# Building a graph's dense adjacency with narrow one-hots: low 7 bits of the source against a combined key

## The diff under test

The source index is split: its low 7 bits become one one-hot of 128 columns, and its high part (12 blocks), the edge type and the destination become one key. VectorE writes, per tile, that one-hot, a one-hot of the key over 16 destinations x 2 types x 12 blocks (384 columns), and two weighted ones over 16 x 12 (192 columns): one of f32 words, each of two bf16 parts, and one bf16 of the third part. TensorE multiplies them in one matmul of 384 columns and three of 192. The three weight parts add up in PSUM, so GpSimd's two additions per window go away, and all edges are the sum of the two types, added once per block of 128 destinations on VectorE. Keys are kept relative to a range of 4 windows and moved on by ScalarE once in 4 windows. A step has 3 tiles in place of 4, the PSUM ring has 3 windows in place of 2, ScalarE evicts a window in two instructions that write runs of 16, and all 96 windows are unrolled (the loop of 4 groups is gone). The basis chunks are the same transfers.

```diff
-STEP = 4
+STEP = 3
-NPART = 6
+TW = W * 2 * NT
+AWW = W * NT
+REL = 4
+RING = 3
...
-        onehot_s = lay(STEP * N, F16, "p (k s) -> p k s", k=STEP)
-        onehot_d = lay(STEP * NPART * W, BF16, "p (k v w) -> p k v w", k=STEP, v=NPART)
+        onehot_s = lay(STEP * P, F16, "p (k s) -> p k s", k=STEP)
+        onehot_t = lay(STEP * TW, F16, "p (k c) -> p k c", k=STEP)
+        onehot_w = lay(STEP * AWW, F32, "p (k c) -> p k c", k=STEP)
+        onehot_w16 = onehot_w.rearrange("p k c -> p (k c)").bitcast(BF16).rearrange("p (k c h) -> p k h c", k=STEP, h=2)
+        onehot_l = lay(STEP * AWW, BF16, "p (k c) -> p k c", k=STEP)
...
 GpSimd
-            with pool.Fori(0, NB) as g:
-                for u in range(GB):
...
-                    pool.tensor_tensor(wsum[:, b, :, :], part[0], part[1], ALU.add).then_inc(wsum_ready[b], 1)
...
-                    pool.tensor_tensor(aw_stage[:, s % 2, :, W * (u % 8):W * (u % 8) + W],
-                                       wsum[:, b, :, :], part[2], ALU.add).then_inc(wparts_free[b], 1)
...
 VectorE
-            with dve.Fori(0, NB) as g:
...
-                            dve.tensor_scalar(onehot_s[:, k, :], iota_s, ecol[:, 0, bass.ds(t, 1)], None, ALU.is_equal)
-                            dve.scalar_tensor_tensor(
-                                onehot_d[:, k, :, :], iota_s[:, bass.ds(w * W, W)].unsqueeze(1).broadcast_to([P, NPART, W]),
-                                ecol[:, 1, bass.ds(t, 1)], vals[:, bass.ds(t, 1), :].rearrange("p o v -> p (o v)").unsqueeze(2).broadcast_to([P, NPART, W]),
-                                ALU.is_equal, ALU.mult).then_inc(onehot_ready[k], 1)
+            def sum_types(s):
+
+                for k in range(RING):
+                    dve.wait_ge(*evicted(PER * s + PER - 1 - k))
+                dve.tensor_tensor(adj[:, 0, :, P * s:P * s + P], typed[:, s % 2, 0, :, :], typed[:, s % 2, 1, :, :], ALU.add).then_inc(typed_summed, 1)
...
+            for w in range(NW):
...
+                with dve.Fori(0, steps) as q:
+                    for k in range(STEP):
...
+                        dve.wait_ge(onehot_free[k], before + q + 1)
+                        dve.tensor_scalar(onehot_s[:, k, :], iota_s[:, 0:P], ecol[:, 0, bass.ds(t, 1)], None, ALU.is_equal)
+                        dve.tensor_scalar(onehot_t[:, k, :], iota_s[:, TW * u:TW * u + TW], krel[:, n % 2, 0, bass.ds(t, 1)], None, ALU.is_equal)
+                        for pairs, weight in ((onehot_w, wpair), (onehot_l, wlast)):
+                            x = dve.tensor_scalar(pairs[:, k, :], iota_s[:, AWW * u:AWW * u + AWW], krel[:, n % 2, 1, bass.ds(t, 1)],
+                                                  weight[:, bass.ds(t, 1)], ALU.is_equal, ALU.mult)
+                        x.then_inc(onehot_ready[k], 1)
+                if w >= PER and w % PER == RING:
+                    sum_types(w // PER - 1)
...
 ScalarE
-                    act.activation(adj[:, 0, :, bass.ds(w * W, W)], win[b][:, :, 0:W], ACT.Copy)
...
-                    act.activation(typed[:, s % 2, :, :, W * (u % 8):W * (u % 8) + W].rearrange("p m j d -> p j m d"),
-                                   win[b][:, :, W:3 * W].rearrange("p j (m d) -> p j m d", m=2), ACT.Copy)
...
-                    act.activation(wparts[:, b, :, :], win[b][:, :, 3 * W:6 * W], ACT.Copy).then_inc(win_free[b], 1)
...
+            def move_keys(n):
+
+                act.wait_ge(krel_ready, n)
+                for a, by in ((0, REL * TW), (1, REL * AWW)):
+                    x = act.activation(krel[:, n % 2, a, :], krel[:, (n - 1) % 2, a, :], ACT.Copy, bias=float(-by))
+                x.then_inc(krel_ready, 1)
...
+                act.activation(typed[:, s % 2, :, :, W * u:W * u + W],
+                               win[b][:, 0, 0:TW].rearrange("p (d m j) -> p m j d", d=W, m=2), ACT.Copy)
+                act.activation(aw_stage[:, s % 2, :, W * u:W * u + W],
+                               win[b][:, 1, 0:AWW].rearrange("p (d j) -> p j d", d=W), ACT.Copy).then_inc(win_free[b], 1)
+                if w % REL == REL - 1 and w // REL + 2 < NW // REL:
+                    move_keys(w // REL + 2)
...
 TensorE
-            with pe.Fori(0, NB) as g:
...
-                            for j in range(NT):
-                                x = pe.matmul(win[b][:, j, 0:NPART * W], onehot_s[:, k, P * j:P * j + P],
-                                              onehot_d[:, k, :, :].rearrange("p v w -> p (v w)"), start=False, stop=True, skip_group_check=True)
...
+                        pe.matmul(win[b][:, 0, 0:TW], onehot_s[:, k, :], onehot_t[:, k, :], start=False, stop=True, skip_group_check=True)
+                        for weighted in (onehot_w16[:, k, 1, :], onehot_w16[:, k, 0, :], onehot_l[:, k, :]):
+                            x = pe.matmul(win[b][:, 1, 0:AWW], onehot_s[:, k, :], weighted, start=False, stop=True, skip_group_check=True)
+                        x.then_inc(onehot_free[k], 1)
```

More of the change, by code:

```diff
@@ L142, in program @@
         ecol = lay(4 * EC, F32, "p (a t) -> p a t", a=4)
-        wrem = lay(2 * EC, F32, "p (a t) -> p a t", a=2)
-        vals = lay(EC * NPART, BF16, "p (t v) -> p t v", v=NPART)
-        iota_s = lay(N, F16)
-        onehot_s = lay(STEP * N, F16, "p (k s) -> p k s", k=STEP)
-        onehot_d = lay(STEP * NPART * W, BF16, "p (k v w) -> p k v w", k=STEP, v=NPART)
+        wpair = lay(EC, F32)
+        wpair16 = wpair.bitcast(BF16).rearrange("p (t h) -> p h t", h=2)
+        wlast = lay(EC, F32)
+        krel = lay(2 * 2 * EC, F32, "p (b a t) -> p b a t", b=2, a=2)
+        iota_s = lay(REL * TW, F16)
+        onehot_s = lay(STEP * P, F16, "p (k s) -> p k s", k=STEP)
[3 more added lines that the diff above has]
+        onehot_l = lay(STEP * AWW, BF16, "p (k c) -> p k c", k=STEP)
         basis = [flat[:, 0:4 * D * 2].bitcast(F32), lay(4 * D, F32)]
@@ L172, in program @@
         ecol_ps = sem("ecol_ps")
+        keys_ready = sem("keys_ready")
         span_ready = sem("span_ready")
@@ L179, in program @@
         onehot_free = [sem(f"onehot_free{k}") for k in range(STEP)]
-        win_free = [sem(f"win_free{b}") for b in range(2)]
-        wparts_free = [sem(f"wparts_free{b}") for b in range(2)]
-        wsum_ready = [sem(f"wsum_ready{b}") for b in range(2)]
+        krel_ready = sem("krel_ready")
+        win_free = [sem(f"win_free{b}") for b in range(RING)]
+        typed_summed = sem("typed_summed")
         row_out = sem("row_out")
@@ L224, in program @@
         block = ctx.enter_context(nc.Block())
[L225 to L232, removed]
-        for u in range(GB):
-            here = []
[L235 to L239, removed]
+        BLOCKS = N // P
+        PER = P // W
+        CH = 2 * 32
+        side, by_window = [], {u: [] for u in range(NW)}
+        for u in range(NW):
+            here = []
+            s, q = u // PER - 1, u % PER
+            if s >= 0 and 1 <= q <= 3:
+                here += [("turn", s, 2 * (q - 1)), ("turn", s, 2 * (q - 1) + 1)]
+            if u == NW - 1:
+                here += [("turn", BLOCKS - 1, n) for n in range(6)]
             if u % 3 != 2:
@@ L245, in program, with evicted, staged_again, side_copied @@
                 side.append(what)
-        NS = len(side)
-        assert NS % 2 == 0
         lot_of = {what: n for n, what in enumerate(side)}
[L250 to L263, removed]
+        def evicted(w):
+            return win_free[w % RING], w // RING + 2
+        def staged_again(s):
+            return lot_of[("turn", s - 2, 5)] + 1
+        def side_copied(n):
+            return n + 3
+        win = [psum[:, 2 * b:2 * b + 2, :] for b in range(RING)]
         bases = [ins[f"L1_gnn_basis{l + 1}"].rearrange("b (j i) o -> (b j) (i o)", j=4) for l in range(2)]
@@ L287, in _, with load_chunk @@
                                      allow_slow_non_contiguous=True).then_inc(weights["att"], 16)
[L289 to L304, removed]
+            def load_chunk(n):
+                l, c = n // (CH // 2), n % (CH // 2)
+                sp.dma_start(basis[n % 2][0:120, :], bases[l][:, c * (4 * D):(c + 1) * (4 * D)]).then_inc(basis_in[n % 2], 16)
             sp.wait_ge(ecol_ps, 1)
             sp.wait_ge(span_ready, 4)
[L309 to L313, removed]
+            load_chunk(0)
+            load_chunk(1)
+            for n in range(CH):
+                l, c = n // (CH // 2), n % (CH // 2)
+                lot = lot_of[("basis", l, c)]
+                if n + 2 < CH:
+                    sp.wait_ge(side_ps, lot + 1)
+                    load_chunk(n + 2)
+                sp.wait_ge(side_out, side_copied(lot))
+                for q in range(4):
+                    sp.dma_start(combs[l][q, :, c, :], ua[32 * q:32 * q + 8, n % 2, :]).then_inc(comb_out[n % 2], 16)
             sp.wait_ge(row_out, 16 * (NT + 1))
@@ L468, in _ @@
                 pool.sem_inc(comb_out[k], 64)
-                pool.sem_inc(win_free[k], 1)
-                pool.sem_inc(wparts_free[k], 1)
```

(153 more changed lines are left out.)

15 lines of the change are left out of this document (6 added, 9 removed).

## The program it belongs to

```python
edge_index = jnp.stack([src, dst])
x = _layernorm(x + _L0_gnn_ref(x, ..., src, dst, ...))             # neigh = segment_sum(h1[src], dst)
x = _layernorm(x + _L1_gnn_ref(x, edge_index, edge_type_2, ...))   # messages by edge type 0 or 1, w = einsum('rb,bio->rio', att, basis)
x = _layernorm(x + _L2_gnn_ref(x, edge_index, ...))                # 5 times: agg = segment_sum(h[src], dst)
x = _layernorm(x + _L3_gnn_ref(x, ..., edge_index, edge_weight))   # messages times edge_weight
```

## Where the time went without the edit

| what | value |
|---|---|
| time, median of 3 (lowest, highest) | 2145.6 us (2144.73, 2150.99) |
| the profiled execution: its own time / its span | 2144.63 / 2142.8 us |
| mean granted TensorE clock | 0.962 |
| TensorE busy, share of the span | 1952.1 us, 91% |
| VectorE busy | 903.6 us, 42% |
| ScalarE busy | 668.2 us, 31% |
| GpSimd busy | 164.2 us, 8% |
| first and last start of the source one-hot (L588) | 30.2 and 457.6 us |

### One profiled run, no edit

The page is one execution under the profiler, slowest core; times in us unless marked ns, Lnnn a source line. Parts: engine busy times, 40 slices in busy tenths (PEclk is TensorE's granted clock), DMA queues, the critical chain, the costliest instruction groups (busy, mean ns, idle before and its releaser), DMA issues.

```text
span 2142.8 us, 32809 instructions
## 1 busy us (share of the span) xinstructions
PE 1952.1 (91%) x11716; PEld 996.0 (46%) x11729; DVE 903.6 (42%) x1780; ACT 668.2 (31%) x1256; POOL 164.2 (8%) x215
## 2 busy tenths in 40 slices
PE   4878787867999998999999999999999999987998
PEld 3656565654433343444444444444444444433443
DVE  6969696952421116210011222245353535386022
ACT  1545444442466604211111100023232323265100
POOL 2424242420000000000000000000000000000000
PEclk9999998987999996999999999999999999998999
DMA  4868686858010005210000110250000000011011
GB/s 104 195 159 197 158 195 153 191 166 301 1 35 0 1 1 172 93 40 1 1 20 1 39 40 31 91 252 6 20 1 25 1 25 1 15 54 64 10 51 48
DMA packets 47436, 158.30 MB, mean 74 GB/s; under 512 B 9316, under 2 KB 11260, under 8 KB 38816
## 3 DMA queue, kind: packets, MB, share of 16 engines
q1 hardware_dynamic: 42880, 142.28, 23.2%
q10 hardware_dynamic: 4384, 13.78, 1.8%
HBM read 120.38 MB, written 35.65 MB: 73 GB/s over the span
## 4 chain that ended last, share of the span: by engine, by line
PE 78%; DVE 7%; issue 5%; DVEq 4%; ACT 3%; DMA 1%; another core or an unknown queue 1%; POOL 0%; ACTq 0%; POOLq 0%
PE psum L1195 28%; PE psum L1181 27%; PE psum L1413 6%; PE psum L1129 5%; PE psum L1264 2%; PE psum L1317 2%; DVE hs L589 2%; PE psum L1095 2%; DVE hs L588 2%; PE psum L1364 2%; DVEq L588 1%; ACT adj L882 1%; DVEq L589 1%; DVEq L575 1%
## 5 line engine op out<-in xcount | busy, mean ns | idle before, releaser
L1195 PE MATMUL psum<-hs,adj 128*128 128x512 f16 x2880 | 643.1, 380 | 0.8 <-DVE hs L693 0.8
L1181 PE MATMUL psum<-wb,xt 128*128 128x512 f32 x1152 | 508.3, 599 | 15.5 <-DVE hs L821 13.4
L1195 PEld LDWEIGHTS psum<-hs,adj 128*128 128x128 f16 x2880 | 280.1, 98 | 354.0 <-issue 37.3
L1181 PEld LDWEIGHTS psum<-wb,xt 128*128 128x128 f32 x1152 | 218.2, 192 | 283.7 <-issue 281.6
L588 DVE TENSOR_SCALAR hs<-hs 128x1536 f16<-128x1536 f16 x384 | 241.2, 628 | 80.1 <-PE psum L1129 48.5
L1129 PE MATMUL psum<-hs 128*128 128x96 bf16 x4608 | 233.8, 210 | 22.2 <-DVE hs L589 18.3
L1129 PEld LDWEIGHTS psum<-hs 128*128 128x128 f16 x4608 | 209.4, 100 | 37.3 <-DVE hs L589 26.9
L589 DVE SCALAR_TENSOR_TENSOR hs<-hs 128x96 bf16 x384 | 166.5, 434 | 0.0
L967 ACT ACTIVATE adj<-hs,pbias 128x512 f32<-128x512 f32 x216 | 134.5, 707 | 86.1 <-PE psum L1264 86.1
L1000 ACT ACTIVATE ua<-ua 128x512 f32<-128x512 f32 x60 | 37.9, 631 | 335.3 <-DVE ua L835 187.6
L772 DVE TENSOR_TENSOR vt<-psum,adj 128x512 f32<-128x512 f32 x24 | 16.6, 692 | 271.9 <-PE psum L1181 271.9
(11 more groups left out here) (211 smaller groups left out, 1599.5 us busy)
## 6 DMA issues: line engine op xcount, KB each, us to landing
hs<-in_L_gnn_basis SPq DMA_DIRECT2D x64, 960.0 KB, 7.6
aw_scratch<-xt ACTq DMA_DIRECT2D x12, 768.0 KB, 4.4
adj<-aw_scratch SPq DMA_DIRECT2D x1, 9216.0 KB, 38.1
x_scratch<-adj SPq DMA_DIRECT2D x24, 256.0 KB, 2.1
hs<-x_scratch SPq DMA_DIRECT2D x24, 256.0 KB, 2.6
ts_scratch<-adj SPq DMA_DIRECT2D x1, 4608.0 KB, 17.9
as_scratch<-adj SPq DMA_DIRECT2D x1, 4608.0 KB, 29.3
adj<-ts_scratch SPq DMA_DIRECT2D x1, 4608.0 KB, 13.9
```

What stands on the lines that cost most here:

```text
L1181: x = pe.matmul(psum[:, bank, :], xt[:, i, k, :], w[:, k, :], start=first and k == 0, stop=last and k == 3)
L1195: x = pe.matmul(psum[:, i % 2 + (4 * half if own else 0), :], adj[:, m, j, P * i:P * i + P], hs[:, t, half, j, :], start=n == 1 or (own an ...
```

## Expected

VectorE was taken to set the build's pace, busy 36 of 40 us, TensorE close behind at 34 us. From 2143 us, 40 + 40 = 80 us off, less some 10 us for basis transfers; forecast 2076 us, range 2040 to 2115.

## On the chip

The edit saved 2.4% of the run time.

The changed kernel took 2095.86 us (median of four, 2094.93 to 2097.11) against 2148.3 us for the kernel before, again a median of four: a ratio of 0.9757, 95% interval 0.9737 to 0.9777, 52 us less. The profiled execution has a span of 2094.7 us; the mean granted clock is 0.961 against 0.962 before.

What follows compares the result with a forecast made beforehand.

Steps and rivals of the forecast that it cites:

- The turns between groups: In the build, straight code drops VectorE's waits of 9.54 and 3.73 us at each of three turns, about 40 us.
- The tiles: In the build, 335 narrow tiles replace 384 wide ones: 347 against 387 us, with type sums and key waits, so 40 us.
- The transfers: Basis transfers, already 82% of DMA time, are asked for sooner by a faster build: some 10 us given back.
- What a tile costs: On VectorE, four narrow writes per tile cost an estimated 0.8 to 0.9 us, plus 0.15 us of waits.
- TensorE's smaller work: In the build, a tile's 12 matmuls become 4 with 960 columns, no longer than before; no saving counted.
- The slower rival: VectorE's four scalar writes cost 1.3 us a tile; build 450 us, kernel 2168 us; chance of slower 0.04.

## Looking back

### Why the prediction was right in its time, and where its sum was wrong

Forecast was 2076 us, range 2040 to 2115 us, faster; measured were 2095.86 us. The sum was 40 us for the turns between the groups of windows and 40 us for cheaper and fewer tiles, less 10 us for the basis transfers. Measured were 52 us. The time lies inside the wide range, 20 us above its forecast, because one of the three terms was far too large.

**The main cause is the straight code.** With its 96 windows unrolled in place of a hardware loop of 4 groups of 24, and nothing else changed, the kernel before took 2100.89 us, a ratio of 0.9771 (0.9749 to 0.9792), 46 us less. The whole change gave 0.9757. Two changed parameters, unrolled windows and steps of 3 tiles with the wide one-hots kept, gave 2091.34 us (0.9731, interval 0.9693 to 0.9768), no slower than the whole change.

**The turns between groups: the size right, a little small, the mechanism told in part.** The prediction took 9.54 us of idle VectorE and 3.73 us behind it at each of three turns, about 40 us. Unrolling alone gave 46 us. But at a turn VectorE's pause was not what ended last, as the kernel before shows at its first turn (start us, duration us, then what; in brackets the idle time ahead and what ended it):

```profile
131.53 1.56 PE L1104 MATMUL psum<-ident,wb 128*128 128x128 f16 x16 [2.88 <-POOL xt L484]
...
135.70 1.22 PE L1107 MATMUL psum<-ident,xt 128*128 128x128 f32 x8 [0.21 <-ACT adj L882]
...
139.55 0.31 DVE L589 SCALAR_TENSOR_TENSOR hs<-hs 128x96 bf16 x1
...
141.71 0.24 PE L1124 MATMUL psum<-hs 128*128 128x2 bf16 x3 [4.79 <-issue]
...
142.04 3.84 PE L1129 MATMUL psum<-hs 128*128 128x96 bf16 x48
```

TensorE had done the old group's one-hots at 128.66 us. It waited for GpSimd's additions, transposed the last block in six side lots up to 136.92 us, stood 4.79 us for nothing shown (5.02 and 4.46 us at the other turns), and began the new group at 141.71 us. VectorE had four tiles ready by 139.86 us, so its own 9.54 us (9.28 us at the other two) were hidden behind this. The first window behind a turn then took TensorE 3.84, 3.56 and 4.02 us for 48 matmuls, against 2.20 us for the next: the granted clock was 0.55 from 141.70 to 146.00 us, so for most of that stretch at the lower of its two levels, 1.2 GHz, and 1.00 behind it. ScalarE loaded its table again at each turn (1.28 us, 4 loads in the build before, 1 when unrolled). Unrolling removes the branch and also spreads the six side lots over later windows; how the 46 us divide between the two was not tried. The trace names no releaser for the pauses of VectorE and TensorE. The Trainium skill, Runtime: NRT & Kernel Launch, section Instruction fetch mechanics, says that a taken branch to a target outside the instruction pages held at the time forces a fetch before execution goes on; the trace agrees in that these pauses of VectorE came at the loop's branch alone and left with it (28.1 us to none), but no row shows a fetch.

**The tiles: the step that failed.** The prediction had 335 narrow tiles at 0.8 to 0.9 us and 0.15 us of waits each, and 12 us of sums and key waits, 347 us, against 384 wide ones at 1.0 us, 387 us, and put the term at 40 us. The 387 us were right (385.4 us). The 347 us, with the 10 us for transfers 357 us, were 376.2 us. The count came out lower, 318, but the tiles took 301 us in place of some 285 us (335 at 0.85 us), as one took 0.95 us in the mean, and the waits 65 us in place of 60 us (50 and the 10 for transfers). In device time the term measured 5 us: unrolled and with the wide one-hots in steps of 4 the kernel took 2100.89 us, and the changed one 2095.86 us. Both pay for their transfers, so these 5 us stand against 40 less 10 us, and their intervals overlap (0.9749 to 0.9792 and 0.9737 to 0.9777): it may be nothing. The times of the builds in the traces, 385.4 us (first to last start, 384 wide tiles, unrolled) and 376.2 us (318 narrow tiles, the changed kernel), show where it went. The unrolled kernel's trace is of an execution of 2111.35 us, 10 us above its median, so the rows show what the time turned into and not the exact gain:

| VectorE, us | unrolled, wide, steps of 4 | changed kernel |
|---|---|---|
| idle before tiles, without the first tile's 2.1 | 34.8 | 64.8 |
| sums of the two types (11 within the build, 0.95 each) | none | 10.5 |
| rest, the tiles | 350.6 (0.91 each) | 300.9 (0.95 each) |
| build | 385.4 | 376.2 |

Of the 50 us less work on tiles, 30 us were given back as waits and 10 us as sums. The waits have two sources.

- *At the start of a window*, 32.5 us in 67 pieces. Between two windows VectorE's sequencer loads a word (305 ns) and unpacks it (211 ns). That the wait belongs to the narrow form is shown: with the same steps of 3 and the basis transfers at a quarter of their bytes in both, the wide form waits 5.7 us there and the narrow one 33.5 us. Steps of 4 hide part of it: 14.7 us. Why the narrow form exposes the set-up is open. It is not that its sequencer runs less far ahead: the last register operation before a tile's first one-hot starts 0.9 us (narrow) and 1.0 us (wide) ahead of it with steps of 3, and 1.5 and 1.4 us with steps of 4, at the last tile of each build.
- *For TensorE*, 32.3 us, part of it behind the basis transfers that TensorE needs for its side lots. With those at a quarter of their bytes the changed kernel took 2083.56 us, 12 us less, and VectorE's waits for TensorE fell to 23.4 us.

**The transfers: about right.** The term was 10 us; with a quarter of the bytes per basis transfer the changed kernel took 12 us less. In the kernel before, with three pauses in the build, TensorE did not wait for them; in the changed kernel it waits 15.2 us. The wide form, unrolled and in steps of 3, gained 21 us from the same light transfers.

**What a tile costs: more than the 0.8 to 0.9 us forecast.** Streamed columns fell from 1632 to 896, yet four instructions took 0.93 us where two took 0.76 us undisturbed. The wide tile lost time to GpSimd: its 96-column instruction took 0.31 us or 0.65 us beside GpSimd's additions, 0.434 us in the mean, and the tile 0.91 us. So the narrow form won GpSimd's silence and paid it back in fixed costs: 0.91 against 0.95 us. The Trainium skill, SBUF — State Buffer, section SBUF: two separate sides, describes the ports that VectorE and GpSimd share as an exclusive lock, held for a whole instruction; the trace agrees, with two durations, 0.30 to 0.32 us for 240 of the 384 instructions and 0.64 to 0.65 us for the other 144, and none between.

**TensorE's smaller work bought nothing.** The prediction expected TensorE's work on a tile to be no longer than before and gave it no term. Its 12 matmuls of a tile became 4, yet in the unrolled build with steps of 3 the changed kernel (2095.86 us) is not faster than the wide one (2091.34 us; the intervals overlap), and with the light transfers it is 13 us slower (2083.56 against 2070.4 us, intervals apart). VectorE's time in these two builds (355.3 and 368.1 us from the first to the last tile's start) shows where the 13 us lie: idle it is alike in both, 56.6 us (wide) and 57.0 us (narrow), as what the narrow form waits more at windows' starts it waits less for TensorE; the tiles are 298.7 and 300.6 us; and the sums of the two types, 10.5 us, come on top in the narrow one. That a narrow form without these sums would be as fast is an inference from these rows. TensorE's clock goes the same way: with light transfers it was granted 0.96 (narrow) against 1.00 (wide) from 60 to 380 us, and the same 512 matmuls of the basis matrices kept it busy 72.9 against 69.1 us; how much of the 13 us this is was not tried.

**The slower rival did not come.** The prediction's way to a slower kernel was that VectorE's four writes of a tile cost 1.3 us. Their durations add up to 1.26 us, but from start to start the tile took 0.93 us, since each instruction starts about 0.08 us before the one ahead of it ends.

The four kernels with full transfers and straight code form a square: wide 2100.89 and 2091.34 us (steps of 4 and 3), narrow 2104.87 and 2095.86 us. Steps of 3 give 9 us in either form, with intervals that just overlap; the narrow form costs about 4 us in either (less than these intervals can tell apart from none). In the loop of groups, with the wide form, steps of 3 gave 20 us.

Open is what makes the 3 us behind the build. From the last tile's start to the end the traced executions took 1685.2 us before, 1688.9 us changed, 1694.1 us unrolled and wide with steps of 4, and 1682.2 us narrow with steps of 4, so a difference of a few us between two kernels need not come from the build. Open is also how the remaining waits for TensorE divide between its side work, its clock and ScalarE's evictions.

### What to carry to other kernels

Look first at the turns of a hardware loop whose body is long: here three turns cost 46 us, and unrolling, one constant and one loop less on SyncE, removed them. Read every engine's pause at a turn, and what was bunched there, before naming the one that costs: VectorE's was the longest and was hidden behind TensorE's path. Cutting streamed columns by splitting one wide instruction into several narrow ones is paid in fixed costs, and in the work that the new form adds beside (here 10.5 us for the sums of the two types); price it against the disturbed and the undisturbed duration of what it replaces. When a stage gets shorter, add up what else it waits for before counting the saving: 66 tiles less, 60 us of VectorE's work, shortened the kernel by 9 us in straight code, since TensorE and background transfers near 80% of the DMA time stood right behind.

### What the runs showed of the hardware

- VectorE's writes of one-hots by a scalar column took 250 ns for 128 columns, 314 ns for 384 (f16), 324 ns for 192 (bf16, two scalars) and 375 ns for 192 in f32: mostly a fixed part (256 columns more cost 64 ns). The f32 output cost 51 ns more than the bf16 one, less than was feared.
- At the loop's three turns VectorE stood 9.54, 9.28 and 9.28 us with no releaser, and TensorE 4.79, 5.02 and 4.46 us; within a group, inner loops with a count read at run time showed no such wait.
- Behind a turn the first 48 matmuls of 96 columns took 3.84 us at a granted clock of 0.55, and the next 48 took 2.20 us at 1.00.
- The basis transfers, 960 KB each, still landed in 8.0 us in the median (7.6 before) with the DMA share at 0.82 from 60 to 380 us (0.72 before): the median transfer hardly slowed, and they were asked for more often. The five longest in the changed kernel's chain of waits took 9.4 to 10.9 us.
